# Linear attention ahead of a mixture of experts: feature maps on parts of the array's rows, one denominator per head, division with the tokens on partitions

### What does this kernel compute?

```python
x = x + xattn(layernorm(x), ctx, ctx, mask, ...)    # x, ctx: (4, 256, 256) float32
x = x + moe_ffn(layernorm(x), ...)                  # 8 experts, top 2, capacity 160 each, plus a shared FFN

def xattn(query, key, value, mask, ...):            # 16 heads of 16, 64 features a head
    q, k, v = heads(query @ Wq.T + bq), heads(key @ Wk.T + bk), heads(value @ Wv.T + bv)
    qp = relu(einsum('bhnd,fd->bhnf', q, Wqf))
    kp = relu(einsum('bhnd,fd->bhnf', k, Wkf)) * mask
    kv = einsum('bhnf,bhne->bhfe', kp, v)
    num = einsum('bhmf,bhfe->bhme', qp, kv)
    den = einsum('bhmf,bhf->bhm', qp, sum(kp, tokens))
    return (num / (den + 1e-8)).reshape(B, S, 256) @ Wo.T + bo
```

### What was edited?

The feature matmuls use 64 rows (keys) or 32 rows (queries) of the array each, and successive matmuls take different rows and different banks. The value tiles hold 17 columns a head (16 values and the mask), so kv, tkv and qkv work on 68 rows or columns where they had 128. The output with its denominators goes from PSUM to `om` in two copies, is turned (`to`) so that tokens are on partitions, divided on VectorE with one reciprocal per head and token, and turned back (`tb`). The four groups of a feature stage are filled almost together. The scaling of the first layer norm goes from ScalarE to GpSimd for entries 1 to 3. The order of the groups, and with it that of every engine, is new.

```diff
 def attention_groups():
+    for b in range(B):
+            order += kf + t2 + to + qf + tc + tx + kv + tb + k + tkv + v + wo + q + qkv
 ...
-        v_hi = sb("v_hi", [P, TT, 4, P], F32R, att)
+        v_hi = sb("v_hi", [P, TT, NH, HV], F32R, att)      # HV = HD + 1, VW = 4 * HV
-        kvt_hi, kvt_lo = sb("kvt_hi", [P, 8, P], F32R, att), sb("kvt_lo", [P, 8, P], F32R, att)
+        kvt_hi, kvt_lo = sb("kvt_hi", [P, 8, VW], F32R, att), sb("kvt_lo", [P, 8, VW], F32R, att)
 ...
+            def ln1_apply(b):                               # on GpSimd
+                eng.wait_ge(att_full, AT[("tx", b - 1, 0)] + 1)
+                eng.wait_ge(ln1_rs, 2 * b + 2)
+                for tt in range(TT):
+                    g.tensor_scalar(xn[:, tt, :], res[:, TT * b + tt, :], rstd[b % 2][:, tt:tt + 1],
+                                    nmr[b % 2][:, tt:tt + 1], ALU.mult, ALU.add).then_inc(ln1_out, 1)
-            def divide(b):                                  # on GpSimd
-                for j in range(2):
-                    g.tensor_tensor(o32[:, j, :], num[j][:, :], rden[j][:, :], ALU.mult).then_inc(divided, 1)
-                    g.tensor_tensor(o_lo[:, j, :], o32[:, j, :], o_hi[:, j, :], ALU.subtract).then_inc(o_split, 1)
 ...
-            def quotients(b, js):                           # on ScalarE
-                    for i in range(2):
-                        a.activation(den[j][FD * i:FD * i + FD, :], bank[FD:P, S * i:S * i + S], ACT.Identity,
-                                     bias=DEN_EPS).then_inc(qkv_copied, 1)
-                    for i in range(2):
-                        a.activation(num[j][FD * i:FD * i + FD, :], bank[0:FD, S * i:S * i + S],
-                                     ACT.Copy).then_inc(qkv_copied, 1)
+            def outputs_copy(b):
+                for j in range(2):
+                    full("qkv", b, j)
+                    a.activation(om[:, 2 * j:2 * j + 2, :], ps[BANK[AT[("qkv", b, j)]]][0:VW, :],
+                                 ACT.Copy).then_inc(qkv_copied, 1)
 ...
             def key_features(b):
-                for j in range(4):
-                    tt, k = j // 2, j % 2
-                    bank = bank_of(("kf", b, j))
-                    full(mm(bank[:, :], split3(k_hi[:, k, tt * P:tt * P + P], k_lo[:, k, tt * P:tt * P + P], *aw(3, 0, 512))))
+                banks = [bank_of(("kf", b, j)) for j in range(4)]
+                for tt in range(TT):
+                    tok = slice(tt * P, tt * P + P)
+                    for k in range(KD):
+                        for p in range(3):
+                            for i in range(2):
+                                rows_i, cols_i = slice(FD * i, FD * i + FD), slice(S * i, S * i + S)
+                                w, m = split3(k_hi[rows_i, k, tok], k_lo[rows_i, k, tok],
+                                              aw_hi[3][rows_i, cols_i], aw_lo[3][rows_i, cols_i])[p]
+                                ins = pe.matmul(banks[2 * tt + i][:, S * k:S * k + S], w, m, start=p == 0, stop=p == 2)
             def query_features(b):
-                for j in range(4):
-                    for i in range(2):
-                        m = 2 * j + i
-                        wh, wl = aw(4, (m % 4) * P, P)
-                        ins = mm(bank[:, i * S:i * S + S], split3(wh, wl, q_hi[:, m // 4, :], q_lo[:, m // 4, :]))
+                banks = [bank_of(("qf", b, i)) for i in range(4)]
+                for k in range(KD):
+                    for p in range(3):
+                        for i in range(4):
+                            rows_i, cols_i = slice(GP * i, GP * i + GP), slice(P * i, P * i + P)
+                            w, m = split3(aw_hi[4][rows_i, cols_i], aw_lo[4][rows_i, cols_i],
+                                          q_hi[rows_i, k, :], q_lo[rows_i, k, :])[p]
+                            ins = pe.matmul(banks[i][:, S * k:S * k + S], w, m, start=p == 0, stop=p == 2)
 ...
+            def turn_outputs(b):
+                for tt in range(TT):
+                    bank = bank_of(("to", b, tt))
+                    for g in range(4):
+                        ins = pe.transpose(bank[:, g * VW:g * VW + VW], om[:, g, tt * P:tt * P + P], ident[0:VW, 0:VW])
+            def turn_back(b):
+                turn(("tb", b, 0), lambda tt: o32[:, tt, :])
 ...
-            def invert(b, j):                               # on VectorE
-                v.reciprocal(rden[j][:, :], den[j][:, :]).then_inc(inverted, 1)
+            def divide(b):
+                for tt in range(TT):
+                    heads = full("to", b, tt)[:, 0:4 * VW].rearrange("p (h x) -> p h x", h=NH)
+                    own(v.tensor_scalar(den[:, tt, :].unsqueeze(2), heads[:, :, HD:HV], DEN_EPS, None, ALU.add))
+                    own(v.reciprocal(rden[:, tt, :], den[:, tt, :]))
+                    evac(v.tensor_tensor(o32[:, tt, :].rearrange("p (h e) -> p h e", h=NH), heads[:, :, 0:HD],
+                                         rden[:, tt, :].unsqueeze(2).to_broadcast([P, NH, HD]), ALU.mult))
```

More of the change, by code:

```diff
@@ L56 @@
 GP = 32
+HV = HD + 1
+VW = 4 * HV
 META = 2
@@ L75, in attention_groups @@
 def attention_groups():
[L77 to L90, removed]
@@ L101, in attention_groups @@
-    bank += [5, 6, 7, 5, 6, 7, 5, 6, 7]
-    return order, bank
+    order, drained = [("tc", 0, 0), ("tx", 0, 0), ("k", 0, 0), ("v", 0, 0), ("q", 0, 0)], []
+    drained += order
+    for b in range(B):
+        last = b == B - 1
+        kf, qf, to, kv, tkv, qkv = ([(stage, c, j) for j in range(n)] for stage, c, n in (
+            ("kf", b, 4), ("qf", b, 4), ("to", b - 1, 2), ("kv", b, 2), ("tkv", b, 2), ("qkv", b, 2)))
+        t2, tb, wo = [("t2", b - 2, 0)], [("tb", b - 1, 0)], [("wo", b - 1, 0)]
+        if b < 2:
+            t2 = []
+        if b < 1:
+            to, tb, wo = [], [], []
+        if last:
+            order += kf + t2 + to + qf + [("lg", 0, 0)] + kv + tb + [("tlg", 0, 0)] + tkv + wo + [("pos", 0, 0)] + qkv
+            drained += kf + t2 + to + qf + tb + [("tlg", 0, 0)] + tkv + wo + [("pos", 0, 0)]
+        else:
+            tc, tx, k, v, q = ([(stage, b + 1, 0)] for stage in ("tc", "tx", "k", "v", "q"))
+            order += kf + t2 + to + qf + tc + tx + kv + tb + k + tkv + v + wo + q + qkv
+            drained += kf + t2 + to + qf[:2] + tc + qf[2:] + tb + tx + k + tkv + v + wo + q
@@ L105, in build_program @@
+    bank = [n % 8 for n in range(len(order))]
+    seam = [("to", B - 1, 0), ("to", B - 1, 1), ("tb", B - 1, 0), ("t2", B - 2, 0), ("wo", B - 1, 0), ("lg", 1, 0),
+            ("tlg", 1, 0), ("t2", B - 1, 0), ("pos", 1, 0), ("lg", 2, 0), ("tlg", 2, 0), ("pos", 2, 0)]
+    order += seam
+    drained += [g for g in seam if g[0] != "lg"]
+    bank += [5 + n % 3 for n in range(len(seam))]
+    return order, bank, drained
 def build_program(nc, x, ctx, attw, wch, adw, gw, bcol_d, bexp_d, brow_d, cst_d, dest_d, pre_d, xbuf, ybuf, out):
-    ORDER, BANK = attention_groups()
+    ORDER, BANK, DRAINED = attention_groups()
@@ L107, in build_program @@
     AT = {g: n for n, g in enumerate(ORDER)}
+    EVAC = {g: n + 1 for n, g in enumerate(DRAINED)}
     with ExitStack() as stack:
@@ L165, in build_program @@
         att = ExitStack()
[L167 to L170, removed]
+        om = sb("om", [VW, 4, S], F32, att)
+        den = sb("den", [P, TT, NH], F32, att)
+        rden = sb("rden", [P, TT, NH], F32, att)
+        o32 = sb("o32", [P, TT, D], F32, att)
         o_hi, o_lo = sb("o_hi", [P, KD, S], F32R, att), sb("o_lo", [P, KD, S], F32R, att)
@@ L278, in kv_blocks, with full_count, key_part @@
         def kv_blocks(dst, b, j, i):
-            c = HD * (2 * j + i)
+            c = HV * (2 * j + i)
             half = slice(FD * i, FD * i + FD)
-            kept = lambda ap: ap.rearrange("p g (s x) -> p g s x", s=2)[:, :, :, c:c + HD]
-            return (kept(dst[half, j::2, :]),
-                    kept(ps[BANK[AT[("tkv", b, j)]]][half, :].rearrange("p (g x) -> p g x", g=4)))
+            return (dst[half, j::2, c:c + HV],
+                    ps[BANK[AT[("tkv", b, j)]]][half, 0:4 * VW].rearrange("p (g x) -> p g x", g=4)[:, :, c:c + HV])
+        def full_count(stage, b, j):
+            last = {"kf": j | 1, "qf": 3}.get(stage, j)
+            return AT[(stage, b, last)] + 1
+        def key_part(t, j):
+            return t[:, j // 2, :, (j % 2) * S:(j % 2) * S + S]
         def down_copies():
@@ L298, in xtok @@
             return x[b].rearrange("(t p) d -> p t d", p=P)
-        EVAC = {g: sum(other[0] not in ("kv", "qkv", "lg") for other in ORDER[:n + 1]) for g, n in AT.items()}
         def wait_finished(eng, group):
@@ L445, in mask_columns @@
                                    (v_lo, mask_lo[:, TT * b + tt:TT * b + tt + 1])):
-                        g.tensor_scalar(dst[:, tt, :, FD:P], ones[:, :].unsqueeze(1).to_broadcast([P, 4, FD]),
+                        g.tensor_scalar(dst[:, tt, :, HD:HV], ones[:, 0:NH].unsqueeze(2),
```

(178 more changed lines are left out.)

50 lines of the change are left out of this document (17 added, 33 removed).

### Where does the old version spend its time?

One profiled execution on the slowest core, in us unless ns is written; L12 is line 12 of the kernel. 1 busy time (PEld: TensorE's weight loads), 2 busy tenths in 40 slices (PEclk: granted clock), 3 DMA queues, 4 the chain that ended last, 5 costly groups with the idle time before them and its releaser, 6 DMA issues.

```text
span 287.6 us, 5998 instructions
## 1 busy us (share of the span) xinstructions
PE 273.4 (95%) x2042; PEld 265.1 (92%) x2042; DVE 224.8 (78%) x512; ACT 188.9 (66%) x391; POOL 112.1 (39%) x131
## 2 busy tenths in 40 slices
PE   7899999999999769999999999999999999999993
PEld 6888999999898669999999999999999999999992
DVE  2687797887899897989798695969779596928396
ACT  3788878969869354748384866849486775725270
POOL 2395764967667657600004040230404022044031
PEclk9999999999999999999999999999999999999998
DMA  7950349820202212260917547191934724011804
GB/s 223 353 215 2 110 145 324 309 93 0 73 3 91 94 37 76 69 220 2 291 73 220 170 133 266 34 320 52 265 120 154 249 64 128 3 32 44 268 26 146
DMA packets 27095, 39.53 MB, mean 137 GB/s; under 512 B 6671, under 2 KB 20518, under 8 KB 27072
## 3 DMA queue, kind: packets, MB, share of 16 engines
q1 hardware_dynamic: 24736, 35.10, 38.2%
q0 software_dynamic: 1920, 3.86, 3.9%
q10 hardware_dynamic: 416, 0.27, 0.3%
HBM read 29.58 MB, written 10.52 MB: 139 GB/s over the span
## 4 chain that ended last, share of the span: by engine, by line
PE 73%; DVE 12%; ACT 8%; issue 2%; DMA 2%; POOL 1%; SPq 0%; DVEq 0%; POOLq 0%
PE bank L861 67%; DVE h_lo L1271 4%; PE bank L1188 2%; DVE h_hi L1482 2%; PE bank L1174 2%; DMA raw<-in_attw 2%; DVE res L1578 1%; ACT xn L596 1%; ACT num L668 1%; ACT den L665 1%; PE bank L884 1%; PE bank L1227 1%; PE bank L992 1%; POOL o_lo L490 1%; DVE slot L1380 1%
## 5 line engine op out<-in xcount | busy, mean ns | idle before, releaser
L553 POOL DMA_INDIRECT ybuf<-yw,to_row x24 | 27.0, 1123 | 70.9 <-ACT yw L810 66.0
L1482 DVE CAST h_hi<-h 128x320 fp32r<-128x320 f32 (+1 forms) x96 | 30.4, 316 | 29.2 <-ACT h L690 28.9
L1271 DVE TENSOR_TENSOR h_lo<-h,h_hi 128x320 fp32r<-128x320 f32 (+1 forms) x96 | 47.5, 495 | 3.3
L861 PE MATMUL bank<-h_hi,ew_hi 128*128 128x320 f32 x128 | 40.7, 318 | 0.0
L861 PE MATMUL bank<-xe_hi,ew_hi 128*128 128x320 f32 x128 | 39.8, 311 | 0.0
L861 PE MATMUL bank<-xe_hi,ew_lo 128*128 128x320 f32 x128 | 39.6, 309 | 0.0
L861 PE MATMUL bank<-h_lo,ew_hi 128*128 128x320 f32 x128 | 39.6, 309 | 0.0
L861 PE MATMUL bank<-h_hi,ew_lo 128*128 128x320 f32 x128 | 39.6, 309 | 0.0
L861 PE MATMUL bank<-xe_lo,ew_hi 128*128 128x320 f32 x128 | 39.6, 309 | 0.0
L1271 DVE TENSOR_TENSOR ew_lo<-raw,ew_hi 128x1024 fp32r<-128x1024 f32 x32 | 39.0, 1221 | 0.2
L690 ACT ACTIVATE h<-bank,bexp 128x320 f32<-128x320 f32 x64 | 32.0, 529 | 8.9 <-PE bank L861 5.3
(11 more groups left out here) (213 smaller groups left out, 834.4 us busy)
## 6 DMA issues: line engine op xcount, KB each, us to landing
raw<-in_wch SPq DMA_DIRECT2D x36, 512.0 KB, 5.8
xbuf<-pre SPq DMA_DIRECT2D x1, 2580.0 KB, 12.0
ybuf<-pre SPq DMA_DIRECT2D x1, 2048.0 KB, 16.7
yk<-ybuf SPq DMA_DIRECT2D x4, 512.0 KB, 5.6
xg<-xbuf SPq DMA_DIRECT2D x8, 224.0 KB, 4.0
raw<-in_attw SPq DMA_DIRECT2D x6, 256.0 KB, 5.5
raw_ad<-in_adw SPq DMA_DIRECT2D x9, 160.0 KB
res<-in_x SPq DMA_DIRECT2D x4, 256.0 KB, 6.6
```

What stands on the lines that cost most here:

```text
L553: g.indirect_dma_start(out=ybuf, out_offset=bass.IndirectOffsetOnAxis(ap=idx, axis=0), in_=yw[par][0:n, j, :], in_offset=None, bounds_chec ...
L861: ins = pe.matmul(dst, w, m, start=start and n == 0, stop=stop and n == len(pairs) - 1)
L1271: return v.tensor_tensor(dst, src, hi, ALU.subtract)
L1482: v.tensor_copy(h_hi[:, m, 0:n], src[:, 0:n]).then_inc(h_hi_done, 1)
```

### How fast was the old version?

| what | before |
|---|---|
| median of 3 runs | 290.56 us |
| the profiled execution: its time, its span | 289.41 us, 287.6 us |
| PE busy over the span | 273.4 us (95%) |
| DVE busy | 224.8 us (78%) |
| ACT busy | 188.9 us (66%) |
| POOL busy | 112.1 us (39%) |
| mean granted TensorE clock | 0.997 |
| chain that ended last | PE 73%, DVE 12%, ACT 8% |

### What happened to the run time?

The edit cost 2.6% of the run time.

The changed kernel takes 297.75 us (median of 4 runs, 297.51 to 298.0) against 290.26 us of the kernel before: ratio 1.0261, 95% interval 1.0243 to 1.028. It is slower by 7.5 us, where 282 us was forecast.

The account below looks back on a forecast made before the run. TensorE was taken to set the pace in the attention part. A gain of 7 us over four entries and 1.5 in the seam, experts unchanged, took 290.6 us to 282, 8 times in 10 between 275 and 288.

Parts of the forecast that it names:

- Matmuls on separate rows overlap: Attention feature stages: keys take 12 slots of 0.12 us, 1.4 us in place of 2.8; queries 6 slots, 0.7 us.
- The prediction's way to the slower side: Attention entries: no overlap, transposes pure cost of 0.9 us an entry on TensorE, seam unchanged, 294 us; slower given 0.07.
- TensorE loses 2.2 us of work an entry: Attention entries: shorter feature stages remove 3.0 us of TensorE work, added transposes cost 0.8 net.
- the query features, put at 1.3 us: Query feature stage of each entry: 1.3 us in place of 2.9, as 24 weight loads will not be free.
- VectorE, ScalarE and GpSimd get lighter: Attention entries: VectorE falls from 15.20 to 13.7 us; ScalarE loses small copies and scaling, GpSimd most wide mask columns.
- Waits give back part, so that an entry gains 2.0 of 2.6 us: Attention entries: feature banks fill in bursts and bring waits, so an entry takes about 16.3 us where TensorE needs 15.7.
- The seam after the last entry gains 1.5 us: Seam behind the last attention entry: loses 3.5 us of reciprocals, gains transposes and handovers, net gain 1.5 us.
- The clock was not in the sum: TensorE's granted clock: the prediction has no term for it.

### Why was the prediction wrong?

The main cause: the changed kernel is 7.5 us slower because TensorE's granted clock falls to half in each of the four attention entries, about 20 us of half clock in all, where the kernel before stood at full clock. It falls in or behind waits most of which stand at the faster feature stages. With 66 matmuls of 128 rows that nobody reads put into those waits, the clock stayed at 1.00 through the entries and the kernel took 290.5 us, against 297.75 us without them and 290.25 us for the kernel before. The clock is thus worth 7.3 us; the gain that was forecast without it had already gone into waits. Two steps of the prediction failed: it allowed 0.6 us of waits an entry, where 3.7 were measured, and it put the clock at nothing, where it cost 7.3 us.

The sum up to the first shared FFN matmul, which starts 8.3 us later: TensorE's waits grew from 2.3 to 14.7 us, 12.4 more; the half clock cost about 7.3 (6.9 by the traces, in which that matmul starts at 91.0 us with the added matmuls and at 97.9 without); what remains, 12.4 + 7.3 - 8.3 = 11.4 us, is an estimate of the work that the change took off TensorE.

- Matmuls on separate rows overlap: right. Key features start two at a time, query features four at a time, every 0.12 us at full clock. The Trainium skill, "TensorEngine Tiling (Array Packing)", Key Properties, says that tiles execute in parallel and that changing the mode drains the engine; the trace agrees on the first, and on the second shows 0.21 us from the last full-row matmul to the first key feature, where the kernel with all rows in its feature matmuls shows 0.12. The prediction's way to the slower side, no overlap and 294 us, did not come about: the time ended on that side with the overlap in place.
- TensorE loses 2.2 us of work an entry, 8.8 in all: right in kind and probably too small; the remainder above is 11.4 us. One term of it is the query features, put at 1.3 us for their weight loads: at full clock six groups of four took 0.9 us from their first start to the next stage's. The entry from which the 2.2 were taken was cut 1.9 us short (18.34 us in place of 20.19), which shifts the stated lengths of an entry but not the gain.
- VectorE, ScalarE and GpSimd get lighter: right. VectorE's reciprocals of a head and token take 253 ns where those of the wide tiles took 1744; over the whole span VectorE is busy 217.6 us against 224.8, ScalarE 177.0 against 188.9, GpSimd 96.4 against 112.1. It brought nothing, because what TensorE waits for is not the sum of their work but when one piece of it is done.
- Waits give back part, so that an entry gains 2.0 of 2.6 us: this step failed first. The key features are over in 1.5 us and TensorE asks at once for four more banks, while in entry 2 ScalarE is still copying outputs, VectorE is at the shared FFN's weights, and its low parts of the keys start 3 us later. The waits are 3.7 us an entry in the mean (6.0 in entry 0, 2.0 to 3.4 in the others), not the 0.6 allowed. Two are of another kind: the order puts the turned input of the next entry ahead of the key-value products, and in entry 0 it waited 2.4 us for GpSimd's scaling, which waited in turn for VectorE's factor; and entry 0's query features waited 2.1 us for the low part of their weights. With the clock held, these waits and what filled them come to 14.0 us, and the time is that of the kernel before. With the features one bank after another on all 128 rows, 24 slots a stage and 3.6 us more TensorE work an entry, 14.4 in all, the kernel took 293.7 us, only 3.2 us more than the overlapped one with the clock held, although it had one stretch at half clock: at least three quarters of the overlap's saving was wait.
- The seam after the last entry gains 1.5 us: it did not. From the first shared FFN matmul to the end it is 197.8 us against 197.9. TensorE is idle 3.0 us in the seam's window against 4.1, but busy 19.1 against 18.3, so what the waits gave back went into more matmul work (the turning of the last outputs there and back was added; its share was not measured).
- The clock was not in the sum: this is the step that turned no gain into a loss. The page before shows a full clock throughout the entries, and it was taken as fixed. It depends on what TensorE does, and the change altered that.

What lowers it is not waiting alone. When the feature matmuls ran one row tile after another, so that TensorE was busy with next to no wait from 79 to 85 us, the clock still fell, at about 85.7 us, and the kernel took 297.0 us. The same matmuls in the same order on all 128 rows kept 1.00 there and took 293.7 us; of the 4.0 us between the two traces 1.9 arose ahead of the first feature matmul and are not due to the rows. The cleaner pair is this: the 66 added matmuls, put on 32 rows in place of 128, kept TensorE as busy as before and did not keep the clock: 298.1 us against 290.5. The Trainium skill, "TensorE: Matmul & The Clock Gate", What's actually happening, says that the clock gate follows how busy the array has been, and that its two states are 1.2 and 2.4 GHz. The two levels agree with 0.50 and 1.00 in these traces. Busy as the profile counts it is not the measure, though: the two runs with few rows were busy and fell.

What stays open: in both pairs the number of rows and the tiling mode of the array change together, so it is not shown which of the two counts. Nor does a wait cost the clock every time: behind the entries the changed kernel passed waits of 1.19 and 1.50 us at 1.00, and the profiled execution with the 66 added matmuls of 128 rows fell to 0.50 in the second of the same two. Which share each of the waits has in the lost clock was not separated. Moving the copies of the outputs behind the key features on ScalarE, or entry 0's turning of the next input back behind the key-value products, was not tried; so it is not shown that the clock or the waits could be recovered in that way.

### What carries over to other kernels?

A matmul stage that shrinks to a quarter gains only what the next stage can use: ask what TensorE will wait for right behind it (which banks, which copies, in which order their engines reach them), and price that wait, not the engine's busy total. Treat a granted clock of 1.00 in the profile before as something the old work earned. A change that opens waits of 1.5 to 2.6 us, or puts matmuls on a part of the rows, can lose it for several microseconds. Matmuls added to the waits as a probe show what it costs, provided they use all the rows (on 32 rows they gained nothing here, 298.1 us).

### What was not expected of the hardware?

The granted clock depends on the rows that a matmul uses, or on the tiling mode that goes with them. The same 66 matmuls of 256 columns, on 128 rows: 1.00 in all four entries, 290.5 us; on 32 rows: stretches at 0.50 in all four, 298.1 us. 48 feature matmuls an entry, one after another, on 128 rows: 293.7 us and half clock in entry 0 only; on 64 and 32 rows: 297.0 us and half clock in entries 0, 2 and 3 (and once ahead of all feature matmuls, which the rows do not explain). That full rows and partial rows start at the same distance, 0.12 us, hides it in a timeline until the clock has fallen.
